# Second pass: all loads of the adjacency on SyncE's queue, partition halves alternating

## The chip, the cores and the metric

The kernel runs on one core of a Trainium2 chip. The metric is the device time of one execution in microseconds; for one core it is the time of that core.

## The reference

Two graph layers over 5120 nodes with 64 features; `adj` is 5120 x 5120 in float32 (105 MB). Every product needs all of it, and the second layer needs the result of the first for all rows, so `adj` is read twice.

```python
u = par_u[0] * par_u[1] * (diag_u[:, None] * ego_u @ W_u) + ego_u      # and i, for the other rows
e = jnp.concatenate([u, i], axis=0)
h = adj @ (adj.T @ e)                                                   # first layer
x = _layernorm(x + layernorm(h) * ln_gamma + ln_beta + x)
h = jnp.tanh(jnp.concatenate([X, tcol], axis=1) @ W1 + b1)              # second layer, X = x
u_intra = h @ W2 + b2
XB = X @ B.T
u_comm = Wt @ XB - jnp.sum(Wt, axis=1, keepdims=True) * XB              # Wt = adj
x = _layernorm(x + u_intra + u_comm)
```

## The kernel before

The program is written engine by engine, with semaphores set by hand; what stands on an engine runs in the order in which it is written.

The first pass goes over `adj` in 20 column blocks of 256 columns. SyncE loads each as ten tiles of 128 partitions x 4 x 256 (512 KB, line 277) into `raw`. TensorE makes the block of `adj.T @ e` (line 690), turns the tiles (line 681), and multiplies the turned tiles with that block (line 711). Then come the rounds (ten groups of four row tiles): layer norm, `XB` and the small network, on all engines, some 625 to 685 us into the span. At their end TensorE makes `Zm`, the set of 40 operands that hold `XB` in the row order that the second pass needs (`make_zm`, line 808), and ScalarE copies it out of PSUM in five copies (line 389).

The second pass, which the change touches, multiplies `adj` with `XB`. It goes over 20 groups of 256 rows, each in two pieces of 2560 columns, so 40 pieces. A piece lies in one of four slots of `raw2`. It has four quarters (`load_quarter`, line 216): quarter q is 256 rows x 640 columns, 640 KB, and is written to partitions 32q to 32q + 31, one load for each quarter. Quarters 0 and 1 thus lie in partitions 0 to 63, quarters 2 and 3 in 64 to 127. Each load is put down by the trace as line 217. VectorE turns a piece with two 32x32-block transposes (`tt_made`, line 640) into one of three buffers of `tt`, and TensorE multiplies each buffer with 20 matmuls (line 844; `tt_read` is raised when a buffer is free). When a group is through, ScalarE copies the sum (line 397), TensorE turns it (line 822), ScalarE copies that (line 401), GpSimd and ScalarE do the last layer norm (lines 471 to 484), and SyncE stores 64 KB (line 290).

The order of the loads: `wait_slot` (line 219) lets piece n be loaded when VectorE has turned piece n - 4; for the first four it waits until the first pass has done with the memory in which the slot lies. SyncE loads quarters 0 and 1 of each piece (line 292 on) and, from the fifth group on, issues the store of the group four back after the second piece. ScalarE loads quarters 2 and 3 (`load_piece`, line 380): four pieces in a row when its part of the rounds is over, the others two pieces at a time ahead of the `finish` of the group two back. VectorE waits for both halves of a slot, on two semaphores.

Of the kernel before, what the change touches and what calls it, by code (L numbers as in the profile page):

```python
# [54 lines left out]
Q = P // BLK  # L55
ROWS2 = 256
RB = ROWS2 // BLK
NG2 = N // ROWS2
PIECES = 2
# [3 lines left out]
SLOTS = 4  # L63
# [22 lines left out]
def build(nc, x, adj, W_u, diag_u, par_u, W_i, diag_i, par_i, ln_gamma, ln_beta, t, B, W1, b1, W2, b2, out):  # L86
    ctx = ExitStack()
    with ctx:
# [3 lines left out]
        def sem(name):  # L92
            return ctx.enter_context(nc.semaphore(name))
# [98 lines left out]
        csums_made, cent_made, sel_made, ones_set = sem("csums_made"), sem("cent_made"), sem("sel_made"), sem("ones_set")  # L192
        xS_copied = sem("xS_copied")
        zm_mm, zm_copied = sem("zm_mm"), sem("zm_copied")
        raw2_sp = [sem(f"raw2_sp{c}") for c in range(SLOTS)]
        raw2_act = [sem(f"raw2_act{c}") for c in range(SLOTS)]
        tt_made, tt_read = sem("tt_made"), sem("tt_read")
        acc_copied, o_turned, ot_made = sem("acc_copied"), sem("o_turned"), sem("ot_made")
        oz_made, o_part, o_made, o_squared = sem("oz_made"), sem("o_part"), sem("o_made"), sem("o_squared")
# [10 lines left out]
        def quarter(n, q):  # L210

            m, c = n // PIECES, n % PIECES
            rows = adj[m * ROWS2:(m + 1) * ROWS2, (c * Q + q) * QW:(c * Q + q + 1) * QW]
            return rows.rearrange("(b r) c -> r b c", r=BLK)

        def load_quarter(eng, n, q, landed):
            eng.dma_start(raw2[q * BLK:(q + 1) * BLK, n % SLOTS, :, :], quarter(n, q)).then_inc(landed, 16)  # L217

        def wait_slot(eng, n):

            if n >= SLOTS:
                eng.wait_ge(tt_made, TPP * (n - SLOTS + 1))
            else:
                free = p1_done if n < SLOTS // 2 else p2_done
                eng.wait_ge(free, 2 * (NG * (NB - 1) + (n % 2 + 1) * NG // 2))
# [14 lines left out]
        def acc(m):  # L240

            return ps[:, BANK_ACC + m % 2, 0:ROWS2]
# [4 lines left out]
        @block.sync  # L247
        def _(sp):
            def load_x(i):
                tiles = slice(X_PARTS[i - 1] if i else 0, X_PARTS[i])  # L250
                sp.dma_start(X[:, tiles, :], x_v[:, tiles, :]).then_inc(x_in[i], 16)

            def load_consts():
                with nc.allow_non_contiguous_dma("small constants, once"):
                    for dst, src in (
                        (gam[:, :], ln_gamma.partition_broadcast(P)),
                        (b2r[:, :], b2.partition_broadcast(P)),
                        (Bs[:, :], B),
                        (w1[:, :], W1[0:D, :]),
                        (w1t[:, :], W1[D:D + 1, :].rearrange("a h -> h a")),  # L260
                        (b1c[:, :], b1.rearrange("(h a) -> h a", a=1)),
                        (tc[:, :], t.partition_broadcast(P)),
                        (w2[:, :], W2),
                    ):
                        sp.dma_start(dst, src).then_inc(consts_in, 16)

            def load_block(J, peeled):
                first_col = J * W if peeled else sp.snap(J * W)
                for g in range(NG):
                    if peeled and 1 <= g < len(X_PARTS):  # L270
                        load_x(g)
                    if peeled and g == NG // 2:
                        load_consts()
                    s = g % RAW
                    if not peeled:
                        sp.wait_ge(p1_done, 2 * (NG * (J - 1) + g + 1))
                    sp.dma_start(raw[:, s, :, :], adj_cols[:, g, :, bass.ds(first_col, W)]).then_inc(raw_in[s], 16)

            load_x(0)
            with nc.allow_non_contiguous_dma("small constants, once"):  # L280
                sp.dma_start(wu[:, :], W_u).then_inc(e_consts_in, 16)
                sp.dma_start(wi[:, :], W_i).then_inc(e_consts_in, 16)
                sp.dma_start(pars[:, 0:2], par_u.partition_broadcast(P)).then_inc(e_consts_in, 16)
            load_block(0, True)
            with sp.Fori(1, NB) as J:
                load_block(J, False)

            def store(m):
                sp.wait_ge(out_made, m + 1)
                sp.dma_start(out_v[:, m * G2:(m + 1) * G2, :], R[:, m * G2:(m + 1) * G2, :]).then_inc(stored, 16)  # L290

            for n in range(PIECES * NG2):
                wait_slot(sp, n)
                for q in (0, 1):
                    load_quarter(sp, n, q, raw2_sp[n % SLOTS])
                if n % PIECES == PIECES - 1 and n // PIECES >= 4:
                    store(n // PIECES - 4)
            for m in range(NG2 - 4, NG2):
                store(m)
            sp.wait_ge(stored, 16 * NG2)  # L300
# [3 lines left out]
        def _(act):  # L304
# [72 lines left out]
                        act.wait_ge(u_mm, g)  # L377
                    act.activation(hid[:, :], ps[:, BANK_HID, :], ACT.Tanh, bias=hbias[:, 0:1]).then_inc(hid_made, 1)

            def load_piece(n):  # L380
                wait_slot(act, n)
                for q in (2, 3):
                    load_quarter(act, n, q, raw2_act[n % SLOTS])

            for n in range(SLOTS):
                load_piece(n)
            for b in range(SETS // ZB):
                act.wait_ge(zm_mm, b + 1)
                act.copy(Zm[:, b * ZB:(b + 1) * ZB, 0:D - 1],
# [2 lines left out]
            def finish(m):  # L392

                act.wait_ge(tt_read, 2 * PIECES * TPP * (m + 1))
                if m >= 2:
                    act.wait_ge(o_turned, m - 1)
                act.copy(accT[:, m % 2, :], acc(m)).then_inc(acc_copied, 1)  # L397
                act.wait_ge(o_turned, m + 1)
                if m:
                    act.wait_ge(o_made, m)  # L400
                act.copy(ot[:, :, :], ps[:, BANK_OUT, 0:G2 * P].rearrange("p (r c) -> p r c", c=P)[:, :, 0:OC]).then_inc(ot_made, 1)  # L401
                act.wait_ge(o_made, m + 1)
                if m:
                    act.wait_ge(ovar_made, m)
                for r in range(G2):
                    act.activation(osq[:, r, :], o[:, r, :], ACT.Square, scale=float(D) ** -0.5,  # L406
                                   accum_out=ovar[:, 0, r:r + 1]).then_inc(o_squared, 1)

            for m in range(2, NG2):
                for c in range(PIECES):  # L410
                    load_piece(m * PIECES + c)
                finish(m - 2)
            finish(NG2 - 2)
            finish(NG2 - 1)


        @block.gpsimd
# [73 lines left out]
        def _(dve):  # L491
# [136 lines left out]

            for n in range(PIECES * NG2):
                slot = n % SLOTS  # L630
                dve.wait_ge(raw2_sp[slot], 32 * (n // SLOTS + 1))
                dve.wait_ge(raw2_act[slot], 32 * (n // SLOTS + 1))
                if n == 0:
                    dve.wait_ge(p1_done, 2 * NG * NB)
                for h in range(TPP):
                    v = n * TPP + h
                    if v >= TBUF:
                        dve.wait_ge(tt_read, 2 * (v - TBUF + 1))
                    blocks = raw2[:, slot, :, h * TJ * BLK:(h + 1) * TJ * BLK].rearrange("p b (j c) -> p j b c", c=BLK)
                    dve.transpose(tt[:, v % TBUF, :, :].rearrange("p j (b r) -> p j b r", r=BLK), blocks).then_inc(tt_made, 1)  # L640
# [233 lines left out]
```

## Time and profile before

| | us |
|---|---|
| median of 2 runs | 1060.16 (1058.79 to 1061.53) |
| profiled execution | 1060.78 |
| its span, first to last instruction | 1059.0 |
| TensorE busy (matmuls) | 917.1 |
| VectorE busy | 407.3 |
| ScalarE busy | 270.3 |
| GpSimd busy | 99.7 |

Busy times are sums over the whole span, which has two passes with different limits; they overlap, and a stage is read from its own stretch. All times below count from the first instruction of the span. PE is TensorE, DVE VectorE, ACT ScalarE, POOL GpSimd, SP SyncE; SPq and ACTq are the issues of DMAs by these engines, and L217 is line 217 of the kernel before. The DMA share is the mean busy share of the core's 16 DMA engines.

### The profile page before, as it was taken

Reading aid. Unit: us, or ns where it says so; the run is one execution under the profiler, and the core shown is the slowest. Engines: PE = TensorE matmul, PEld = TensorE weight load, DVE = VectorE, ACT = ScalarE, POOL = GpSimd, SP = SyncE. Lnnn points to the kernel's source line nnn. Section 1 sums busy time; section 2 is a strip of 40 time slices with the busy share of each in tenths; the row PEclk is TensorE's granted clock in tenths of the full one; section 3 lists DMA queues with packets and bytes.
Section 4 is the critical chain, followed back from the end, with each engine's and each line's share of the span. In section 5 each row is a group of like instructions: output and inputs, shape, how many; then the busy total and the mean of one; then the engine's idle time right before and its main releaser. Section 6 shows DMA issues by size and latency. Waiting matters only on the chain.

```text
span 1059.0 us, 17760 instructions
## 1 busy us (share of the span) xinstructions
PE 917.1 (87%) x7062; PEld 614.6 (58%) x7062; DVE 407.3 (38%) x416; ACT 270.3 (26%) x422; POOL 99.7 (9%) x182
## 2 busy tenths in 40 slices
PE   6889999999999999999999999997766666566665
PEld 4566666666666666666666667784434344343443
DVE  1122222222222222222222237358665465565664
ACT  1333333333333333333333334410000000000000
POOL 3210000000000000000000016301101101101012
PEclk9999999999999999999999999869988888888877
DMA  8545565555555556555555352499999999999991
GB/s 226 153 139 179 179 186 172 178 178 178 178 178 178 179 178 188 171 178 178 178 178 177 116 100 51 86 238 323 318 318 295 284 260 289 284 287 289 296 277 26
DMA packets 161457, 213.01 MB, mean 201 GB/s; under 512 B 17964, under 2 KB 120468, under 8 KB 161428
## 3 DMA queue, kind: packets, MB, share of 16 engines
q1 hardware_dynamic: 139312, 160.11, 52.3%
q10 hardware_dynamic: 22116, 52.49, 18.0%
q8 instruction: 21, 0.34, 0.1%
q14 instruction: 8, 0.07, 0.0%
HBM read 211.26 MB, written 1.31 MB: 201 GB/s over the span
## 4 chain that ended last, share of the span: by engine, by line
PE 67%; DMA 25%; DVE 3%; SPq 2%; issue 1%; ACT 1%; POOL 1%; ACTq 0%; POOLq 0%; DVEq 0%
DMA raw<-in_adj_dram 25%; PE ps L681 20%; PE ps L690 19%; PE ps L711 16%; PE ps L844 3%; DVE tt L640 2%; PE ps L813 2%; SPq L217 2%; PE ps L665 1%; PE ps L789 1%; PE ps L776 1%; PE ps L781 1%; PE ps L698 1%; PE ps L654 1%; PE ps L758 1%
## 5 line engine op out<-in xcount | busy, mean ns | idle before, releaser
L844 PE MATMUL ps<-tt,Zm 128*64 128x256 f32 x1600 | 223.6, 441 | 114.4 <-DVE tt L640 113.1
L334 ACT COPY AT<-ps 128x1024 f32<-128x1024 f32 x200 | 202.7, 1013 | 365.8 <-PE ps L681 306.5
L530 DVE TENSOR_TENSOR hT<-hT,ps 128x512 f32<-128x512 f32 x200 | 137.5, 687 | 373.2 <-PE ps L711 373.2
L640 DVE STREAM_TRANSPOSE tt<-raw 128x2560 f32<-128x2560 f32 x80 | 222.5, 2822 | 139.4 <-DMA raw<-in_adj_dram 122.4
L844 PEld LDWEIGHTS ps<-tt,Zm 128*64 128x64 f32 x1600 | 137.5, 159 | 194.1 <-issue 112.3
L681 PE MATMUL ps<-ident,raw 128*128 128x128 f32 x1600 | 221.1, 282 | 2.0 <-DVE out_sel L564 2.0
L690 PE MATMUL ps<-raw,E 128*64 128x256 f32 x1600 | 220.4, 397 | 0.0
L681 PEld LDWEIGHTS ps<-ident,raw 128*128 128x128 f32 x1600 | 173.6, 142 | 75.8 <-issue 75.2
L711 PE MATMUL ps<-AT,y 128*64 128x256 f32 x1600 | 204.1, 380 | 0.4 <-DVE y L524 0.4
L711 PEld LDWEIGHTS ps<-AT,y 128*64 128x64 f32 x1600 | 114.5, 138 | 58.0 <-issue 0.7
L690 PEld LDWEIGHTS ps<-raw,E 128*64 128x64 f32 x1600 | 98.2, 138 | 61.5 <-issue 31.8
L401 ACT COPY ot<-ps 128x130 f32<-128x130 f32 x20 | 5.4, 268 | 204.3 <-PE ps L822 204.3
L439 POOL MEMSET sq<- 128x520 f32 x1 | 0.5, 531 | 564.6 <-PE ps L690 564.6
L471 POOL TENSOR_TENSOR oz<-Z,ot 128x128 f32<-128x128 f32 x20 | 8.0, 402 | 308.7 <-ACT ot L401 308.7
L397 ACT COPY accT<-ps 128x256 f32<-128x256 f32 x20 | 7.4, 372 | 92.0 <-PE ps L844 92.0
L524 DVE COPY y<-ps 128x128 f32<-128x128 f32 x20 | 5.9, 293 | 54.0 <-PE ps L698 54.0
L445 POOL TENSOR_TENSOR rstd<-sqsum,minus_half 128x4 f32<-128x4 f32 x20 | 20.0, 1012 | 14.8 <-DVE sqsum L578 14.8
L513 DVE SCALAR_TENSOR_TENSOR E<-ps,pp,X 128x256 f32<-128x256 f32 x10 | 4.8, 484 | 39.5 <-PE ps L665 39.5
L406 ACT ACTIVATE osq<-o 128x64 f32<-128x64 f32 x40 | 9.9, 248 | 31.2 <-POOL o L478 31.2
L813 PE MATMUL ps<-BTc,xS 64*128 64x64 f32 x80 | 17.3, 418 | 0.0
L813 PEld LDWEIGHTS ps<-BTc,xS 64*128 64x128 f32 x80 | 17.1, 330 | 0.1
L318 ACT COPY hT<-ps 64x512 f32<-64x512 f32 x10 | 5.8, 579 | 40.5 <-PE ps L654 40.5
(77 smaller groups left out, 336.7 us busy)
## 6 DMA issues: line engine op xcount, KB each, us to landing
raw<-in_adj_dram SPq DMA_DIRECT2D x200, 512.0 KB, 3.5
raw<-in_adj_dram SPq DMA_DIRECT2D x80, 640.0 KB, 24.0
raw<-in_adj_dram ACTq DMA_DIRECT2D x80, 640.0 KB, 16.8
out_dram<-X SPq DMA_DIRECT2D x20, 64.0 KB, 26.2
X<-in_x_dram SPq DMA_DIRECT2D x1, 512.0 KB, 7.5
X<-in_x_dram SPq DMA_DIRECT2D x1, 384.0 KB, 8.8
X<-in_x_dram SPq DMA_DIRECT2D x1, 256.0 KB, 6.6
X<-in_x_dram SPq DMA_DIRECT2D x1, 128.0 KB, 2.3
```

The source lines that it names most:

```text
L217: eng.dma_start(raw2[q * BLK:(q + 1) * BLK, n % SLOTS, :, :], quarter(n, q)).then_inc(landed, 16)
L334: act.copy(AT[:, g, :, :], ps[:, b0:b0 + CH, :]).then_inc(at_ready, 1)
L445: pool.tensor_tensor(rstd[:, ln, :], sqsum[:, ln, :], minus_half[:, :], ALU.pow).then_inc(ready, 1)
L530: dve.tensor_tensor(cols, cols, ps[:, BANK_P2 + g % 2, :], ALU.add).then_inc(h_added, 1)
L640: dve.transpose(tt[:, v % TBUF, :, :].rearrange("p j (b r) -> p j b r", r=BLK), blocks).then_inc(tt_made, 1)
L654: ins = pe.transpose(ps[0:D, BANK_XST, r * P:(r + 1) * P], xs[:, g % 2, r, :], ident[:, :])
L665: ins = pe.matmul(ps[:, BANK_E, r * D:(r + 1) * D], xsT[:, r * P:(r + 1) * P], w[:, :], start=True, stop=True)
L681: ins = pe.transpose(ps[:, BANK_T + g % 2 * CH + k, r * P:(r + 1) * P], raw[:, g, r, k * P:(k + 1) * P], ident[:, :])
L690: ins = pe.matmul(ps[half:half + D, BANK_YT, 0:W], E[:, i, :], raw[:, g, r, :], start=(i < 2), stop=(i >= T - 2))
L711: ins = pe.matmul(ps[k * D:(k + 1) * D, BANK_P2 + g % 2, c * HN:(c + 1) * HN], y[:, k, :], AT[:, g, k, c * HN:(c + 1) * HN], start=True, s ...
L813: ins = pe.matmul(ps[:, BANK_ZM + b % 2, i * D:(i + 1) * D], xS[:, b * ZB + i, :, :].rearrange("k q c -> k (q c)"), BTc[:, :], start=True, ...
L844: ins = pe.matmul(acc(m)[half:half + D, :], Zm[:, k, :], tt[:, v % TBUF, i, :], start=(k < 2), stop=(k >= SETS - 2))
```

## The change

SyncE issues all four quarters of every piece, in the order 0, 2, 1, 3; ScalarE issues none, and its `finish` calls stand one after the other. One semaphore per slot takes the place of two, and VectorE waits once for 64 where it waited twice for 32. What is loaded, where to, and when a slot counts as free stays as it was.

```diff
@@ -192,8 +192,7 @@
         csums_made, cent_made, sel_made, ones_set = sem("csums_made"), sem("cent_made"), sem("sel_made"), sem("ones_set")
         xS_copied = sem("xS_copied")
         zm_mm, zm_copied = sem("zm_mm"), sem("zm_copied")
-        raw2_sp = [sem(f"raw2_sp{c}") for c in range(SLOTS)]
-        raw2_act = [sem(f"raw2_act{c}") for c in range(SLOTS)]
+        raw2_in = [sem(f"raw2_in{c}") for c in range(SLOTS)]
         tt_made, tt_read = sem("tt_made"), sem("tt_read")
         acc_copied, o_turned, ot_made = sem("acc_copied"), sem("o_turned"), sem("ot_made")
         oz_made, o_part, o_made, o_squared = sem("oz_made"), sem("o_part"), sem("o_made"), sem("o_squared")
@@ -291,8 +290,8 @@
 
             for n in range(PIECES * NG2):
                 wait_slot(sp, n)
-                for q in (0, 1):
-                    load_quarter(sp, n, q, raw2_sp[n % SLOTS])
+                for q in (0, 2, 1, 3):
+                    load_quarter(sp, n, q, raw2_in[n % SLOTS])
                 if n % PIECES == PIECES - 1 and n // PIECES >= 4:
                     store(n // PIECES - 4)
             for m in range(NG2 - 4, NG2):
@@ -377,13 +376,6 @@
                         act.wait_ge(u_mm, g)
                     act.activation(hid[:, :], ps[:, BANK_HID, :], ACT.Tanh, bias=hbias[:, 0:1]).then_inc(hid_made, 1)
 
-            def load_piece(n):
-                wait_slot(act, n)
-                for q in (2, 3):
-                    load_quarter(act, n, q, raw2_act[n % SLOTS])
-
-            for n in range(SLOTS):
-                load_piece(n)
             for b in range(SETS // ZB):
                 act.wait_ge(zm_mm, b + 1)
                 act.copy(Zm[:, b * ZB:(b + 1) * ZB, 0:D - 1],
@@ -406,12 +398,8 @@
                     act.activation(osq[:, r, :], o[:, r, :], ACT.Square, scale=float(D) ** -0.5,
                                    accum_out=ovar[:, 0, r:r + 1]).then_inc(o_squared, 1)
 
-            for m in range(2, NG2):
-                for c in range(PIECES):
-                    load_piece(m * PIECES + c)
-                finish(m - 2)
-            finish(NG2 - 2)
-            finish(NG2 - 1)
+            for m in range(NG2):
+                finish(m)
 
 
         @block.gpsimd
@@ -628,8 +616,7 @@
 
             for n in range(PIECES * NG2):
                 slot = n % SLOTS
-                dve.wait_ge(raw2_sp[slot], 32 * (n // SLOTS + 1))
-                dve.wait_ge(raw2_act[slot], 32 * (n // SLOTS + 1))
+                dve.wait_ge(raw2_in[slot], 16 * Q * (n // SLOTS + 1))
                 if n == 0:
                     dve.wait_ge(p1_done, 2 * NG * NB)
                 for h in range(TPP):
```

SyncE, from the end of the first pass on: the loop's last 512 KB load, then the pieces' loads and the stores (`raw` in the rows of 32x8x640 is `raw2`). Before:

```order
L277 DMA raw<-in_adj_dram 128x4x256
L285 REGISTER_ALU
L285 COMPARE_AND_BRANCH
L217 DMA raw<-in_adj_dram 32x8x640 x20
L290 DMA out_dram<-X 128x2x64
L217 DMA raw<-in_adj_dram 32x8x640 x4
```

After:

```order
L276 DMA raw<-in_adj_dram 128x4x256
L284 REGISTER_ALU
L284 COMPARE_AND_BRANCH
L216 DMA raw<-in_adj_dram 32x8x640 x40
L289 DMA out_dram<-X 128x2x64
L216 DMA raw<-in_adj_dram 32x8x640 x8
```

Ten pieces are 40 loads where they were 20, and 8 loads stand between two stores where 4 stood.

ScalarE, from its last work in the rounds through the copies of `Zm` to the first group's `finish`. Before:

```order
L378 ACTIVATE hid<-ps,hbias 128x512
L217 DMA raw<-in_adj_dram 32x8x640 x8
L389 COPY Zm<-ps 128x8x63 x5
L217 DMA raw<-in_adj_dram 32x8x640 x4
L397 COPY accT<-ps 128x256
L401 COPY ot<-ps 128x130
L406 ACTIVATE osq,ovar<-o 128x64 x2
```

After:

```order
L377 ACTIVATE hid<-ps,hbias 128x512
L381 COPY Zm<-ps 128x8x63 x5
L389 COPY accT<-ps 128x256
L393 COPY ot<-ps 128x130
L398 ACTIVATE osq,ovar<-o 128x64 x2
```

The eight loads ahead of the `Zm` copies are gone, and so are the four that stood ahead of each group's `accT` copy.

## Rows read from the trace of the kernel before

**Rows 1.** The page: busy tenths and GB/s in 40 equal slices of the span.
```profile
span 1059.0 us, 17760 instructions
...
PE   6889999999999999999999999997766666566665
...
DVE  1122222222222222222222237358665465565664
...
DMA  8545565555555556555555352499999999999991
GB/s 226 153 139 179 179 186 172 178 178 178 178 178 178 179 178 188 171 178 178 178 178 177 116 100 51 86 238 323 318 318 295 284 260 289 284 287 289 296 277 26
```

**Rows 2.** Waits from 640 us on: who waited for whom, us in total, times, longest.
```profile
DVE tt L640 <- DMA raw<-in_adj_dram: 122.4, 31, 6.8
PE ps L844 <- DVE tt L640: 113.1, 51, 7.3
```

**Rows 3.** Stretches (us): length, busy time by engine, TensorE clock, DMA share, GB/s.
```profile
50.00:570.00 520.00, 516.68 (x4270) 345.73 (x4268) 126.30 (x204) 184.38 (x195) 3.92 (x6) 1.00 0.57 176
612.60:617.20 4.60, 4.60 (x42) 3.02 (x37) 1.21 (x2) 1.36 (x2) 0.00 (x0) 1.00 1.06 201
720.00:750.00 30.00, 22.86 (x180) 14.26 (x176) 23.20 (x9) 3.05 (x16) 6.64 (x16) 0.94 1.04 333
750.00:1030.00 280.00, 178.58 (x1240) 111.51 (x1240) 164.18 (x60) 17.66 (x86) 36.82 (x86) 0.85 1.05 290
860.00:864.00 4.00, 3.65 (x33) 1.93 (x28) 1.59 (x1) 0.00 (x0) 0.50 (x2) 1.00 1.06 206
```

**Rows 4.** Queues (q1 SyncE, q10 ScalarE) in 50:570, 720:750 (two lines) and 860:864: packets, MB, share.
```profile
q1 hardware_dynamic: 91980, 91.34, 57.1%
...
q10 hardware_dynamic: 2074, 5.00, 52.2%
q1 hardware_dynamic: 2073, 4.98, 51.9%
...
q1 hardware_dynamic: 341, 0.82, 105.9%
```

**Rows 5.** SyncE's loads: 610 to 700 in order of time; those of 661 to 666.
```profile
610.00 87.96 SPq L217 DMA_DIRECT2D raw<-in_adj_dram  x10
...
L217 SPq DMA_DIRECT2D raw<-in_adj_dram x2: 312/312/312, 660.8 to 661.5; - x2
```

**Rows 6.** ScalarE in order of time, 682 to 700: start, us, what, idle before.
```profile
682.70 5.53 ACTq L217 DMA_DIRECT2D raw<-in_adj_dram  x8
689.04 0.58 ACT L389 COPY Zm<-ps 128x504 f32<-128x504 f32 x1 [5.66 <-PE ps L813]
```

**Rows 7.** VectorE in order of time, 684 to 727.
```profile
685.44 0.42 DVE L623 TENSOR_TENSOR X<-X,ps 128x256 f32<-128x256 f32 x1 [4.27 <-PE ps L789]
691.56 5.57 DVE L640 STREAM_TRANSPOSE tt<-raw 128x2560 f32<-128x2560 f32 x2 [5.70 <-DMA raw<-in_adj_dram]
...
707.55 19.20 DVE L640 STREAM_TRANSPOSE tt<-raw 128x2560 f32<-128x2560 f32 x7 [5.76 <-PE ps L844]
```

**Rows 8.** DMA from 610 to 620 us: busy tenths and GB/s in 40 slices.
```profile
DMA  0002958589999999999999999999940000000000
GB/s 0 0 0 31 154 72 123 164 358 389 287 205 195 225 195 184 195 195 225 184 184 195 225 195 205 184 195 225 174 72 10 0 0 0 0 0 0 0 0 0
```

**Rows 9.** The page: DMA issues of the stores, KB each, us to landing.
```profile
out_dram<-X SPq DMA_DIRECT2D x20, 64.0 KB, 26.2
```

**Rows 10.** What SyncE waited for, 640 to 1015.
```profile
SPq L217 <- DVE tt L640: 115.0, 23, 35.3
SPq L217 <- PE ps L711: 24.2, 1, 24.2
```

**Rows 11.** VectorE in order of time from 1036 us.
```profile
1036.76 11.02 DVE L640 STREAM_TRANSPOSE tt<-raw 128x2560 f32<-128x2560 f32 x4 [3.54 <-DMA raw<-in_adj_dram]
```

**Rows 12.** Landing of the loads issued from 750 to 1030 us.
```profile
DMA to landing us min/median/max: 9.7/20.2/33.0
```

## The prediction

> **What bounds the kernel now.** I read the page first: the two lines of 40 slices [rows 1]. In the first pass (slices 1 to 23) the DMA engines are about half busy; from slice 27 on, some 690 us into the span, they stand at nine tenths in every slice but the last, while TensorE and VectorE fall to five to eight tenths. Then the waits of the second pass [rows 2]: VectorE waits 122.4 us for adjacency loads, and TensorE 113.1 us for VectorE's transposes. The loads end last, so this stage costs what its bytes cost: 160 loads of 640 KB (655.4 kB), two of the four quarters of each piece on each queue.
>
> Next, the rate of those loads, by stretch [rows 3] and by queue [rows 4]. The DMA engines are fully busy (share 1.04 to 1.06) in three of these stretches, and yet the rate differs. With SyncE's queue alone, loading quarters 0 and 1 (partitions 0 to 63), it is 201 and 206 GB/s (612.6 to 617.2, 860 to 864). With both queues at work it is 333 GB/s (720 to 750), one half of the partitions on each. One queue as such is not the limit: in the first pass SyncE's queue alone brings 176 GB/s at a share of 0.57, 309 GB/s for the time it is busy, with loads over all 128 partitions. So what holds a quarter at about 200 GB/s is that its bytes go to one half of the partitions, and the old split kept both halves busy. From 750 to 1030 the mean is 290 GB/s: stores now stand in SyncE's queue, and while one queue runs short the other runs at its one-half rate, as at 860.
>
> **The change part by part.** Four terms make the new span: when the steady loading starts, the time of a load, the stores, and the tail.
>
> Start. SyncE issues quarters 0 and 1 as soon as a slot is free, the first at 610.00 and those of slot 3 at 660.8 to 661.5 [rows 5]. ScalarE issues its eight only at 682.70, behind the rounds [rows 6]. Now SyncE issues all four of slot 3 at about 661; even at 3.28 us each (below) they are in by 675, before VectorE is free at 685.86 [rows 7]. Its 5.70 us wait for DMA goes, so pieces 0 and half of 1 are turned by 694. What is late next is TensorE: all three buffers of tt are then full, and VectorE's fourth transpose waits for the first products, as now at 707.55 [rows 7]. Those hang on the Zm copies, which wait for TensorE (5.66 us before the first [rows 6]) and not for the 5.53 us of issues that ScalarE loses; that edit I cost at nothing. Piece 4 goes into slot 0 from 691.4 and is in by 704.5. At 707.55 + 19.20/7 = 710.3 piece 1 is turned, its slot is free, and from there loads follow without a gap. By then 5 pieces, 20 loads, are in; 140 are left.
>
> Time of a load. All 140 now follow each other in one queue, quarters 0, 2, 1, 3, so the partition half changes with each load. The trace of before has no such sequence. Its bounds: if loads overlap so well that both halves are always written, 655.4 kB at 333 GB/s is 1.97 us; if each load runs out before the next begins, 655.4/200 = 3.28 us. Between them lies a row that shows how much the path takes in ahead of the half that is written: the first load into an idle queue [rows 8]. In slices of 0.25 us it starts with 358, 389 and 287 GB/s before it settles near 200; the excess over 200 is (158 + 189 + 87) x 0.25 = 109 kB. If the path holds that much for one half while it already fills the other, 109 kB of each load cost nothing: (655.4 - 109)/200 = 2.73 us. I take 2.65, a little less, since any lead of one DMA engine over another also puts both halves to work; the 0.08 is my choice. 140 x 2.65 = 371.0 us.
>
> The rule that speaks against this change stands in the Trainium skill, SBUF — State Buffer, section "Door 1: The DMA port swizzle": partitions 0 to 63 reach no more ports than 0 to 31, half of them all. The rate of one queue alone, 200 to 206 GB/s against 333, agrees. Its section "Can I just issue two DMAs to hit both halves?" says that one transfer at partition 0 and one at partition 64 gain only 6% over a single one. The trace disagrees for two queues (333 against 201 is 66%); for one queue no run here shows it yet, and a load would be 3.28/1.06 = 3.09 us by it.
>
> Stores. 64 KB each [rows 9], about 16 of the 20 inside the loading; in one queue nothing is interleaved with them, so 65.5 kB at 200 GB/s, 0.33 us: 5.3 us. A store's wait (four groups behind) stands ahead of the next loads on SyncE. Before 1015 SyncE waits for slots alone (115.0 and 24.2 us) and for no store [rows 10]; three pieces of loads behind it, over 30 us, cover it. If that cover were gone, each store would cost the lag itself, some microseconds. Four issues instead of two cost SyncE 4 x 0.31 = 1.2 us per piece [rows 5], hidden by the same queue. VectorE's two waits become one; each piece still takes 2 x 2.79 = 5.57 us there, below the 10.6 us of its loads, so it does not bound.
>
> Tail. Now the last two pieces come in together, and VectorE has four transposes, 1036.76 to 1047.78 [rows 11]. In one queue the last piece comes 10.6 us after the one before it, so two transposes (5.57) and the rest of the span (1059.0 - 1047.78 = 11.2) follow the last landing: 16.8 us.
>
> Sum: 710.3 + 371.0 + 5.3 + 16.8 = 1103.4 us of span. The profiled run took 1060.78 for 1059.0, 1.8 more: 1105.2. That run lies 0.6 above the median of those shown, which I leave. With p for the time of a load, the time is 734.2 + 140 p; the old time is met at p = 2.33. For comparison, 290 GB/s in the stretch 750 to 1030 is 2.26 us per load. The head start (20 loads in at 710) does not pay for a load that takes 0.4 us more.
>
> **The rivals.**
> - Loads run one after the other, p from 2.9 to 3.28. For it: each time a queue is alone the rate is 200 to 206, however full the queue. Against: two queues reach 333 with loads that change halves packet by packet, so a DMA engine can have writes for both in hand. 734.2 + 140 x 3.28 = 1193. The sentence of the Trainium skill (SBUF — State Buffer, "Can I just issue two DMAs to hit both halves?") gives 734.2 + 140 x 3.09 = 1167.
> - No change, p from 2.18 to 2.48: the path holds about twice what the first load shows. Time 1039 to 1081. For it: the first load shows only what an idle path takes.
> - Faster, by one mechanism: the DMA engines come apart by about one load, so that at any time half of them write one half of the partitions and half the other, all through the 140 loads. It decides from p = 2.18 down; at 1.97 the time is 1010. For it: the queue is always full, landing takes up to 33.0 us from issue [rows 12], so a lead can build. Against: a piece is used when its slowest engine is done, so an engine ahead runs dry and starts level again.
> - That the change does not do what it says: the order of instructions shows that ScalarE issues nothing in the second pass. What could fail is the head start; without it (24.6 us, from 685.4 to 710) the sum is about 25 us more, inside the range.
>
> **How the numbers follow.** Partial overlap (2.48 to 2.9, 1081 to 1140) 0.42; one after the other 0.25; no change 0.16; faster 0.17. A measurement here can tell about 2% from no change, 1039 to 1081. Slower is the first two, 0.67. The range: down to p = 2.11, 1030, where about 0.1 is left out, and up to p = 3.2, 1182, where under 0.1 is. Slower cases hold most of it; the likeliest's own range is 1081 to 1140.
>
> **What would show it.** Right: in the new profile the rate from 720 to 1030 is near 655.4/2.65 = 247 GB/s at a share above 1, SyncE's queue alone carries it, VectorE's wait for the loads grows from 122 towards 170 us, nothing loads between about 704 and 710, and the last landing is near 1087. Wrong: a steady rate of 290 and more, or gaps in the DMA share. At 200 to 212 GB/s the step of the time of a load is wrong in size, towards the first rival.

## The result and the profile after

| | us |
|---|---|
| before, median of 2 runs | 1060.16 (1058.79 to 1061.53) |
| after, median of 2 runs | 1142.26 (1140.62 to 1143.90) |
| ratio after to before | 1.083, 95% interval 1.069 to 1.097 |
| profiled execution after, and its span | 1143.90, 1142.1 |

The change makes the kernel 8.3% slower, on the side that was forecast and inside the range, but 37 us above the predicted 1105. That is outside the likeliest case's own 1081 to 1140 and in the band of the first rival.

The page of the kernel after, its lines of DMA in 40 slices (28.6 us each) and of the queues:

```profile
span 1142.1 us, 17759 instructions
...
DMA  9555555555555555565548638999999999999994
GB/s 237 168 167 183 174 177 182 178 173 181 183 172 178 183 176 174 182 181 174 178 129 168 128 76 164 213 216 220 221 225 225 226 223 222 223 222 223 224 225 86
...
q1 hardware_dynamic: 161072, 212.54, 75.3%
...
q10 hardware_dynamic: 356, 0.05, 0.0%
```

Against [rows 1]: in the second pass the DMA engines are just as full, and the rate, 238 to 323 GB/s in the full slices of before, is now 213 to 226. ScalarE's queue (q10) has only its small constants left; SyncE's carries everything.

The same by stretch, with the columns of [rows 3]:

```profile
25.00:35.00 10.00, 8.66 (x68) 6.53 (x68) 2.32 (x6) 3.27 (x5) 3.02 (x5) 1.00 1.04 331
700.00:720.00 20.00, 19.13 (x172) 12.53 (x170) 20.00 (x8) 1.60 (x7) 2.59 (x6) 1.00 0.85 172
720.00:740.00 20.00, 12.36 (x86) 7.48 (x84) 10.04 (x4) 1.23 (x6) 2.60 (x6) 0.75 1.06 213
720.00:1030.00 310.00, 179.04 (x1110) 109.16 (x1106) 143.75 (x52) 16.22 (x79) 33.64 (x79) 0.79 1.06 222
1080.00:1120.00 40.00, 22.09 (x138) 13.27 (x140) 21.32 (x8) 1.60 (x7) 3.54 (x8) 0.77 1.05 224
```

From 720 to 1030 the rate is 222 GB/s at a DMA share of 1.06, where before had 290 from 750 on and 333 with both queues level. It starts at 213 and ends at 224. At 206, SyncE's queue alone in before [rows 3], a load takes 3.18 us; alternating the halves has brought 3 to 9% on that. Between 700 and 720 the share is 0.85: the gap ahead of the steady loading, when all slots are full.

VectorE in order of time, at the start and at the end of the second pass:

```profile
677.95 8.29 DVE L627 STREAM_TRANSPOSE tt<-raw 128x2560 f32<-128x2560 f32 x3
699.82 24.65 DVE L627 STREAM_TRANSPOSE tt<-raw 128x2560 f32<-128x2560 f32 x9 [13.58 <-PE ps L831]
...
1125.75 5.57 DVE L627 STREAM_TRANSPOSE tt<-raw 128x2560 f32<-128x2560 f32 x2 [5.81 <-DMA raw<-in_adj_dram]
```

These answer to [rows 7] and [rows 11]. Pieces 0 and half of 1 are turned at once, with no wait for DMA. The fourth transpose waits for TensorE's first products (13.58 us), and the last piece brings two transposes, not four. With them the span is cut into the prediction's terms. Loads flow without a gap from 699.82 + 2.79 = 702.6 to the last landing at 1125.7, and 16.4 us remain:

| term | predicted us | measured us |
|---|---|---|
| start of the steady loading | 710.3 | 702.6 |
| 140 loads and the stores | 371.0 + 5.3 = 376.3 | 423.1 |
| tail | 16.8 | 16.4 |
| span | 1103.4 | 1142.1 |

With 5.3 us for the stores, a load takes (423.1 - 5.3)/140 = 2.98 us; 2.65 was predicted.

The waits from 640 us on, who waited for whom (total, times, longest), and SyncE's own up to 1095, while it still had loads to issue:

```profile
DVE tt L627 <- DMA raw<-in_adj_dram: 217.4, 34, 7.1
PE ps L831 <- DVE tt L627: 175.3, 37, 7.5
```

```profile
SPq L216 <- DVE tt L627: 65.8, 13, 28.4
...
SPq L289 <- POOL X L472: 5.1, 4, 2.3
```

VectorE's wait for loads grows from 122.4 [rows 2] to 217.4 us and TensorE's for VectorE from 113.1 to 175.3: the loads are the stage's limit more than before. The stores' wait in SyncE's queue is 5.1 us in four places.

SyncE's loads from 720 on, with the time from issue to landing:

```profile
L216 SPq DMA_DIRECT2D raw<-in_adj_dram x129: 312/2729/7005, 718.4 to 1102.6; - x129
...
DMA to landing us min/median/max: 19.8/21.7/28.2
```

Every load lands 19.8 to 28.2 us after its issue (9.7 to 33.0 before [rows 12]): the queue is never short of work. What is missing is rate.

The start is 7.7 us earlier than in before for a reason that the change has no part in: the first pass ran faster at its beginning. From 25 to 35 us TensorE does 68 matmuls after (the first row of the stretches above). The same stretch of before:

```profile
25.00:35.00 10.00, 8.66 (x39) 5.27 (x35) 0.82 (x2) 2.13 (x4) 1.45 (x2) 1.00 0.77 243
```

39 matmuls in the same busy time, with the granted clock at 1.00 in both rows; why the two runs differ here is not shown. Other kernels with the same first pass fall on either side of this: the first load of the second pass was issued at 601.53 in e6 and 609.88 in e7 below.

### The profile page after: what moved, and what is told of

Read it like the earlier page. It is cut to its first block, busy times and chain, and to the rows that moved or that the text cites. A ratio compares the mean times of both kernels' runs of the same rounds, so it can differ in the third digit from the quotient of the medians.

```text
span 1142.1 us, 17759 instructions
## 1 busy us (share of the span) xinstructions
PE 938.0 (82%) x7062; PEld 623.6 (55%) x7062; DVE 406.9 (36%) x416; ACT 269.9 (24%) x422; POOL 99.7 (9%) x182
## 4 chain that ended last, share of the span: by engine, by line
PE 61%; DMA 18%; SPq 13%; DVE 4%; issue 2%; ACT 1%; POOL 1%; POOLq 0%; ACTq 0%; DVEq 0%
PE ps L668 18%; PE ps L677 18%; DMA raw<-in_adj_dram 17%; PE ps L698 15%; SPq L216 11%; DVE tt L627 3%; PE ps L831 2%; SPq L289 2%; PE ps L800 2%; PE ps L652 1%; PE ps L776 1%; PE ps L763 1%; PE ps L768 1%; PE ps L685 1%; PE ps L745 1%
## 5 line engine op out<-in xcount | busy, mean ns | idle before, releaser
L831 PE MATMUL ps<-tt,Zm 128*64 128x256 f32 x1600 | 252.3, 487 | 176.7 <-DVE tt L627 175.3
L627 DVE STREAM_TRANSPOSE tt<-raw 128x2560 f32<-128x2560 f32 x80 | 222.4, 2822 | 231.0 <-DMA raw<-in_adj_dram 217.4
L831 PEld LDWEIGHTS ps<-tt,Zm 128*64 128x64 f32 x1600 | 151.6, 178 | 270.9 <-issue 165.0
L677 PE MATMUL ps<-raw,E 128*64 128x256 f32 x1600 | 217.7, 393 | 0.0
L809 PEld LDWEIGHTS ps<-out_sel,accT 128*128 128x128 f32 x80 | 10.4, 190 | 8.3 <-issue 7.3
```

The lines of the kernel that those rows point to most:

```text
L677: ins = pe.matmul(ps[half:half + D, BANK_YT, 0:W], E[:, i, :], raw[:, g, r, :], start=(i < 2), stop=(i >= T - 2))
L831: ins = pe.matmul(acc(m)[half:half + D, :], Zm[:, k, :], tt[:, v % TBUF, i, :], start=(k < 2), stop=(k >= SETS - 2))
```

## The experiments

Two theories stand against each other. A: what limits a load is the half of the partitions it is written to, and each change of half in the queue saves a little time. B: what limits is that there is one queue in place of two. Times of before on the chips used below were 1052 to 1056 us in the median. The stretches quoted have the columns of [rows 3].

**e1: order 0, 1, 2, 3.** The half changes after every second load.

```diff
-                for q in (0, 2, 1, 3):
+                for q in (0, 1, 2, 3):
```

> One queue, order 0, 1, 2, 3: the partition half changes after every second load, not after each. The changed kernel took 2.98 us per load where 3.28 would be 200 GB/s, so 0.30 us is saved per load. Theory A (what limits is the half; each change of half saves a fixed 0.30 us, because the DMA engines are not quite level): half the changes, 0.15 us saved per load, 140 x 0.15 = 21 us more than the changed kernel, about 1163 us, rate near 210 GB/s. Rival B (what limits is that there is one queue; the halves do not matter): no change, 1142 us.

Measured: 1168.39 us (median of 4), ratio to before 1.109 (1.100 to 1.119), 26 us above the changed kernel where A gave 21 and B none. The stretch:

```profile
720.00:1030.00 310.00, 169.31 (x1036) 102.47 (x1034) 138.41 (x50) 15.57 (x77) 33.62 (x78) 0.77 1.06 209
```

209 GB/s against 222. The order of the halves matters at the same queue and the same loads. B falls in its pure form.

**e2 and e3: smaller loads, the half changes more often.** Each quarter is cut by row blocks into 2 (e2) or 4 (e3) loads, all four quarters in turn for each cut.

```diff
-                for q in (0, 2, 1, 3):
-                    load_quarter(sp, n, q, raw2_in[n % SLOTS])
+                for part in range(PARTS):
+                    for q in (0, 2, 1, 3):
+                        load_quarter(sp, n, q, part, raw2_in[n % SLOTS])
```

> One queue, each quarter in two loads of four row blocks (320 KB), order 0, 2, 1, 3 for the first parts, then again for the second: the half changes twice as often. Theory A (0.30 us saved per change): 3.28 - 2 x 0.30 = 2.68 us per quarter, 140 x 0.30 = 42 us less than the changed kernel, about 1100 us, rate near 245 GB/s. Rival B (one queue is the limit): 1142 us or more, since the loads are smaller.

> One queue, each quarter in four loads of two row blocks (160 KB, four packets on each DMA engine). Theory A: 3.28 - 4 x 0.30 = 2.08 us per quarter, about 1142 - 140 x 0.90 = 1016 us, rate near 315 GB/s; SyncE issues 16 loads per piece, 16 x 0.31 = 5 us of 8.3, so issuing does not bound yet. Rival B: 1142 us or more.

Measured: e2 1101.98 us in the median of 4, but from 1064.31 to 1116.01; ratio 1.049 (1.037 to 1.060). e3 1071.56 us; ratio 1.017 (1.010 to 1.025). Two stretches of e2, from its run of 1064.31 us, then one of e3, from a run of 1086.88:

```profile
720.00:910.00 190.00, 118.28 (x778) 72.31 (x776) 103.14 (x38) 11.89 (x59) 25.87 (x60) 0.82 1.06 240
960.00:1030.00 70.00, 48.18 (x390) 29.66 (x388) 52.51 (x20) 6.14 (x30) 12.96 (x30) 0.98 1.05 361
```

```profile
720.00:1030.00 310.00, 198.46 (x1326) 125.11 (x1322) 173.20 (x63) 19.37 (x95) 40.36 (x94) 0.84 1.06 261
```

e2 has 240 GB/s up to 910, as A had it (245); then the rate rises to 361, more than two queues ever gave in before. e3 has 261 and not 315: 655.4 kB take 2.51 us, so a change saves (3.28 - 2.51)/4 = 0.19 us, not 0.30. At e3's median, 15 us less, a change saves 0.22 us if all of that lies in the loads. What a change saves is no constant of the path. More changes bring more, but less than in proportion.

**e10: e2 once more.**

> The same kernel as e2 (one queue, each quarter in two loads), a second profile. In the first the rate was 238 to 251 GB/s up to about 920 us and then rose to 381. If the DMA engines drift apart until their spread exceeds a part's time, the rise comes again, at another time or not at all, with a rate of 235 to 255 ahead of it; if it belongs to a place in the program, it comes at 920 us again.

Measured: 1032.78 us in one run.

```profile
720.00:830.00 110.00, 67.13 (x439) 41.00 (x435) 58.68 (x22) 6.51 (x31) 13.11 (x31) 0.82 1.06 232
870.00:990.00 120.00, 90.77 (x702) 57.23 (x698) 91.50 (x33) 10.10 (x49) 21.01 (x49) 0.94 1.05 371
```

232 GB/s, then 371; the rise falls at about 840 to 870, not at 920. So it belongs to no place in the program. That the DMA engines have then come apart by about one small load, half of them in one half of the partitions, fits the rate; the traces show a part of it. Each load raises its semaphore 16 times as it lands, as many times as there are DMA engines. In e2 the first of these records of a piece comes 0.3 us after the last of the piece before at 728 us, and 1.3 us before it at 926; in e10 0.2 us after at 722, and 0.9 us before at 856. Read as one record for each engine, the engines have come 1.1 to 1.6 us further apart when the rate rises, about the time of one such load (1.2 to 1.3 us). But coming apart is not enough: in e3 the lead is 1.1 us at 757, more than the 0.65 us of a 160 KB load, and 3.1 us at 1031, and its rate stays below 280 GB/s up to there. What else the rise needs, these runs don't show.

**e4: two queues, each with both halves.** The kernel before, SyncE with quarters 0 and 2, ScalarE with 1 and 3.

```diff
-                for q in (0, 1):
+                for q in (0, 2):
...
-                for q in (2, 3):
+                for q in (1, 3):
```

> The kernel before with the quarters dealt out otherwise: SyncE loads 0 and 2, ScalarE 1 and 3, so that each queue changes halves and both may be in the same half at once. Theory A (halves): when both queues are in one half the rate is about 200, when they are apart 333; they start nearly level, so between 1075 and 1140 us. Rival B (two queues are what makes 333): as before, 1060 us.

Measured: 1113.56 us (median of 5); ratio 1.057 (1.048 to 1.066).

```profile
720.00:1030.00 310.00, 178.74 (x1174) 109.51 (x1170) 153.00 (x56) 17.76 (x88) 38.28 (x89) 0.80 1.06 242
```

Two queues, all else as before, and 242 GB/s in place of 290. It is the split by halves that made the two queues fast.

**e5: one queue, each load over both halves.** The same bytes in the same 640 KB loads and 2560-byte runs, but each over 128 partitions.

```diff
-            return rows.rearrange("(b r) c -> r b c", r=BLK)
+            return rows.rearrange("(b r) c -> r b c", r=P)
...
-            eng.dma_start(raw2[q * BLK:(q + 1) * BLK, n % SLOTS, :, :], quarter(n, q)).then_inc(landed, 16)
+            eng.dma_start(raw2[:, n % SLOTS, q * RB // Q:(q + 1) * RB // Q, :], quarter(n, q)).then_inc(landed, 16)
```

> The changed kernel with the same bytes in the same four loads per piece on SyncE's queue, but each load written to all 128 partitions x 2 blocks x 640 instead of 32 partitions x 8 blocks x 640 (rows land in other places, so what is multiplied is not the second layer's product; all counts and sizes are as in the changed kernel). Theory A (the half of the partitions is the limit, not the one queue): at least the 309 to 333 GB/s that the trace of before shows, 140 x (2.98 - 2.05) = 130 us less than the changed kernel, about 1012 us. Rival B (one queue is the limit): 213 to 225 GB/s and 1142 us.

Measured: 963.61 us (median of 5), ratio 0.924 (0.912 to 0.935).

```profile
720.00:930.00 210.00, 162.46 (x1354) 99.25 (x1354) 178.56 (x65) 19.99 (x98) 42.91 (x99) 1.00 1.04 396
```

396 GB/s through SyncE's queue alone, 19% above what two queues reached at 720 to 750 in before. Neither the one queue nor the number of bytes and loads holds the changed kernel at 222 GB/s. The edit also changes the order in which a load's 256 rows are read; in e4, where each load is as in before, only the dealing out of the halves differs. With both, A stands.

**e6: the head start alone.** The kernel before, with SyncE loading all quarters of the first four pieces.

```diff
-                for q in (0, 1):
-                    load_quarter(sp, n, q, raw2_sp[n % SLOTS])
+                for q in ((0, 1, 2, 3) if n < SLOTS else (0, 1)):
+                    load_quarter(sp, n, q, (raw2_sp if q < 2 else raw2_act)[n % SLOTS])
...
-            for n in range(SLOTS):
-                load_piece(n)
```

> The kernel before, with only the first four pieces loaded wholly by SyncE; everything after on two queues as before. This is the start term alone. Theory A: 20 loads in at 710 us where before had about 16, 4 x 2.26 = 9 us less than before, about 1050 us. Rival (the start is hidden, since TensorE starts the products at the same time and the DMA engines stay the bound from another cause): no change, 1060 us.

Measured: 1053.32 us (median of 10), ratio 1.007 (1.000 to 1.014): no gain.

```profile
690.00:720.00 30.00, 28.95 (x205) 22.10 (x206) 16.21 (x7) 2.97 (x9) 2.57 (x6) 0.76 0.82 197
720.00:1030.00 310.00, 205.16 (x1436) 127.27 (x1432) 187.56 (x68) 21.26 (x103) 44.22 (x103) 0.85 1.04 289
```

The slots are full early, and so the DMA engines stand idle in part from 690 to 720 (share 0.82, 197 GB/s); a stretch that before filled:

```profile
690.00:720.00 30.00, 29.13 (x196) 23.75 (x197) 20.86 (x8) 2.96 (x6) 0.57 (x2) 0.72 1.05 248
```

Afterwards the rate is 289, as in before. What is loaded earlier is given back while the slots wait for TensorE's first products. Since e6 began its second pass 8 us before the profiled run of before, e7 below is the fairer comparison.

**e7, e8, e9: the stores issued by GpSimd.** The same edit on e6 (e7), on the changed kernel (e8) and on the kernel before (e9):

```diff
@@ SyncE
-                if n % PIECES == PIECES - 1 and n // PIECES >= 4:
-                    store(n // PIECES - 4)
-            for m in range(NG2 - 4, NG2):
-                store(m)
@@ GpSimd, at the end of finish(m)
+                pool.wait_ge(out_made, m + 1)
+                pool.dma_start(out_v[:, tiles, :], R[:, tiles, :]).then_inc(stored, 16)
```

> As the run before, and the stores issued by GpSimd instead of SyncE. Theory A (before falls from 333 to 290 GB/s because stores in SyncE's queue put the two queues out of balance): the rate from 750 us on is near 325, 280 x (1 - 290/325) = 30 us less than the run before, about 1020 us. Rival (the fall has another cause): within 5 us of the run before.

> The changed kernel with the stores issued by GpSimd. The prediction costed the stores in SyncE's queue at 16 x 0.33 = 5.3 us, of which the bytes stay: theory A 0 to 5 us less, 1137 to 1142 us. Rival (SyncE's waits for stores hold the loads up): 15 us less or more, and fewer slices below a full DMA share.

> The kernel before, its loads as they were, only the stores issued by GpSimd. Theory A (the stores in SyncE's queue cost it the step from 333 to 290 GB/s): near the run with the head start as well, 1007 us, and the rate about 335 GB/s from 750 us on. Rival (head start and stores help only together): 1030 us or more.

Measured: e7 1006.61 us, ratio 0.957 (0.934 to 0.979). e9 1004.12 us, ratio 0.947 (0.938 to 0.956). e8 1149.76 us in the median, from 1115.00 to 1156.66. Stretches of e7, e8 and e9:

```profile
690.00:720.00 30.00, 29.13 (x195) 23.55 (x196) 16.42 (x7) 2.96 (x6) 0.61 (x2) 0.72 0.73 175
750.00:980.00 230.00, 160.66 (x1218) 101.09 (x1216) 161.56 (x58) 17.58 (x85) 49.02 (x101) 0.93 1.04 337
```

```profile
720.00:1110.00 390.00, 223.62 (x1403) 136.46 (x1400) 185.76 (x68) 20.87 (x102) 58.69 (x121) 0.79 1.05 223
```

```profile
690.00:720.00 30.00, 29.13 (x185) 24.45 (x187) 18.48 (x7) 3.27 (x6) 0.00 (x0) 0.68 1.05 238
750.00:960.00 210.00, 150.00 (x1155) 94.11 (x1153) 151.77 (x55) 16.33 (x79) 45.29 (x94) 0.93 1.04 348
```

In e7 and e9 the rate stays at 337 and 348 GB/s to the end. So the step from 333 to 290 in before came with the stores as SyncE issues them. The edit changes two things in one, the queue and the form of the stores: 256 packets of 256 bytes each from SyncE, 16 of 4096 bytes from GpSimd. These runs don't part the two. Nor is it shown that the balance of the queues is the whole of it. By the packet records, taken microsecond by microsecond, from 750 to 1030 one of before's two queues moved next to nothing in a tenth of the time, with 204 to 207 GB/s from the other; that is 0.10 x (333 - 206) = 13 of the 43 GB/s. While both ran the rate was still only 295. In e7 and e9 neither queue ran dry.

e9 without the head start is as fast as e7 with it, as e6 says; e7's stretch from 690 to 720 has the same gap (share 0.73). e7 began its second pass when before did (609.88 and 610.00): 19 loads have landed by 710 where before has 16, but 36 by 750 where before has 35.

In e8, without stores in SyncE's queue, the rate is 223 where the changed kernel has 222, so on one queue they cost little beyond their bytes; by the time alone, with runs 42 us apart, e8 decides nothing. e9, two queues by halves and the stores elsewhere, is faster than before and after both.

## Why the prediction was right or wrong

- **What bounds the stage: right.** The prediction took it that a quarter's 200 GB/s comes from its half of the partitions and not from the queue. e5 (396 GB/s on one queue) and e4 (242 on two) show it.
- **Start: the place right, its worth overrated.** VectorE's wait for DMA went, TensorE's first products came next, and nothing was lost on ScalarE, whose first Zm copy waits as long as it did (5.66 us, [rows 6]):

```profile
681.22 0.58 ACT L381 COPY Zm<-ps 128x504 f32<-128x504 f32 x1 [5.66 <-PE ps L800]
```

  The 7.7 us that the start came early belong to the first pass. The head start itself brought nothing measurable in e6, where 9 us were expected.
- **Time of a load: mis-sized.** This is the step that failed: "if the path holds that much for one half while it already fills the other, 109 kB of each load cost nothing", 2.73 us, taken as 2.65. It measured 2.98. The 109 kB were misread from [rows 8]: the five slices ahead of the three are packets of the same load, at 31 to 164 GB/s, and fall short of 200 by (169 + 46 + 128 + 77 + 36) x 0.25 = 114 kB, as much as the three exceed it. Counted from its first packet the load shows no lead; and both loads of that row go to the lower half, so it could not show what a change of half does. Against 200 GB/s, 3.28 us, a load saved 0.30 us in the mean and 0.20 at the start (213 GB/s, 3.08 us), not 0.63. 140 x 0.33 = 46 us; less the 7.7 us of the early start, which was luck and hid part of the miss, that is about the 39 us by which the span was missed. What sets the 0.30 us is not shown; e3's smaller saving says that it is not a fixed amount for each change.
- **The rivals.** The first, one after the other with p from 2.9 to 3.28, is the case that came: 2.98. The sentence of the Trainium skill (SBUF — State Buffer, "Can I just issue two DMAs to hit both halves?") has 6% for two transfers on two halves. On one queue the trace agrees to begin with: 213 against 200 to 206 GB/s is 3 to 6.5%, later 224, 9 to 12%. On two queues it does not (333), and there the measurement decides. What was put against the faster rival, that an engine ahead starts level again, is not so: in the changed kernel the first landing record of a piece moves from 1.2 us after the last of the piece before (719 us) to 1.4 us before it (1079 us). The rate gains only 11 GB/s by then; a rise of the kind that this rival describes came with half the load size (e2, e10). The 0.42 rested on [rows 8] as misread, so the 0.25 on the first rival was too small beside it.
- **Stores: right in size, as far as the runs show.** 5.3 us were put down; they were not measured by themselves. In e8, with the stores on GpSimd, the stretch of the table's second row takes 1129.8 - (704.9 + 2.8) = 422.1 us against 423.1, and the changed kernel's wait for stores is 5.1 us in 455.
- **Tail: right**, 16.4 for 16.8 us. The wait of VectorE was to grow towards 170 us and grew to 217, as the load term did.

## What to carry to other kernels

Loads that all go to the same half of the partitions run at some 200 GB/s here however full the queue is, and putting the two halves one after the other in one queue, in loads of 640 KB, adds only about a tenth; two queues with one half each keep both halves busy, and so do loads over all partitions where the layout allows them (e5 puts the rows in other places, so its product is not the layer's). When two queues share a stream by halves, small transfers in one of them can cost far more than their bytes: 20 stores of 64 KB, as SyncE issued them, cost this kernel 5%, and GpSimd, which moves them in larger packets, won it back. A head start brought nothing measurable here, where the buffers fill and wait for something else.

## What was not expected of the hardware

One queue reached 396 GB/s with loads of 640 KB over 128 partitions in runs of 2560 bytes (e5), above the 333 to 348 that two queues by halves gave, which had looked like the ceiling. A stream of 320 KB loads with alternating halves ran at 232 to 240 GB/s for 110 to 190 us and then, with nothing changed in the program, at 361 to 371 (e2, e10), at another time in each run. Its cause is open, and with it the spread of e2's times from 1064 to 1116 us.
